# A token-mixing scan begun on half of its key channels, in a fused cross-attention and RWKV kernel

**Trace summary.** The page is one execution under the profiler, slowest core; times in us unless marked ns, Lnnn a source line. Parts: engine busy times, 40 slices in busy tenths (PEclk is TensorE's granted clock), DMA queues, the critical chain, the costliest instruction groups (busy, mean ns, idle before and its releaser), DMA issues.

```text
span 151.0 us, 2797 instructions; the slowest of 8 cores (148.1 to 151.0 us)
## 1 busy us (share of the span) xinstructions
PE 142.4 (94%) x1063; PEld 118.3 (78%) x1063; DVE 98.0 (65%) x243; ACT 74.7 (49%) x190; POOL 38.9 (26%) x58
## 2 busy tenths in 40 slices
PE   7999999999989969999999799999899999999991
PEld 7988785777778759888877699999759356888881
DVE  0386867787844075875766666359999993457813
ACT  3131625856953068977765965172400942019510
POOL 1001930000000410052002003924399978000000
PEclk9999999999999999999999999999999999999999
DMA  3899999999999899999999763000000000000001
GB/s 104 230 275 338 226 106 253 334 362 314 296 197 166 272 348 326 309 325 324 348 349 341 289 265 143 0 0 0 4 4 0 0 0 0 4 0 0 0 0 54
DMA packets 6433, 26.08 MB, mean 173 GB/s; under 512 B 700, under 2 KB 1256, under 8 KB 5140
## 3 DMA queue, kind: packets, MB, share of 16 engines
q1 hardware_dynamic: 6420, 25.90, 56.6%
HBM read 25.70 MB, written 0.20 MB: 172 GB/s over the span
## 4 chain that ended last, share of the span: by engine, by line
PE 54%; issue 22%; DMA 7%; POOL 6%; DVE 5%; ACT 4%; SPq 1%; DVEq 0%; ACTq 0%; POOLq 0%
PE PS L593 9%; PE PS L536 9%; DMA arena<-in_hk 7%; PE PS L644 4%; PE PS L630 4%; POOL v_w_lo L1207 4%; PE PS L364 4%; PE PS L366 3%; PE PS L365 3%; PE PS L576 3%; PE PS L729 3%; PE PS L653 3%; PE PS L713 2%; ACT L757 2%; POOL arena L1212 2%
## 5 line engine op out<-in xcount | busy, mean ns | idle before, releaser
L536 PEld LDWEIGHTS PS<-arena 128*128 128x128 f32 x128 | 16.3, 191 | 1.6 <-issue 0.3
L371 PE MATMUL PS<-arena 128*128 128x128 f32 x104 | 15.7, 307 | 1.0 <-POOL arena L1199 1.0
L371 PEld LDWEIGHTS PS<-arena 128*128 128x128 f32 x104 | 14.9, 220 | 2.0 <-POOL arena L1199 1.0
L536 PE MATMUL PS<-arena 128*128 128x100 f32 x128 | 16.2, 273 | 0.1
L1255 POOL TENSOR_TENSOR arena<-arena 128x400 f32<-128x400 f32 x15 | 15.1, 1052 | 4.3 <-ACT arena L906 3.3
L593 PE MATMUL PS<-arena 128*128 128x100 f32 x128 | 16.0, 274 | 0.0
L593 PEld LDWEIGHTS PS<-arena 128*128 128x128 f32 x128 | 15.7, 192 | 0.1
L1130 DVE TENSOR_TENSOR_SCAN arena<-PS,arena 128x400 f32<-128x400 f32 x16 | 15.6, 977 | 0.0
L774 ACT ACTIVATE arena<-arena 100x461 f32<-100x461 f32 x16 | 10.7, 672 | 6.4 <-DVE arena L971 6.4
L1048 DVE TENSOR_TENSOR down_w_lo<-arena,down_w_hi 128x512 fp32r<-128x512 f32 x16 | 11.0, 687 | 0.5 <-ACT down_w_hi L829 0.4
L1212 POOL TENSOR_TENSOR arena<-arena 100x512 f32<-100x512 f32 x2 | 2.5, 1261 | 30.9 <-DMA arena<-in_mlp_b 30.9
(11 more groups left out here) (186 smaller groups left out, 305.9 us busy)
## 6 DMA issues: line engine op xcount, KB each, us to landing
arena<-in_up_w SPq DMA_DIRECT2D x8, 512.0 KB, 21.3
arena<-in_down_w SPq DMA_DIRECT2D x8, 512.0 KB, 22.6
arena<-in_hk SPq DMA_DIRECT2D x4, 512.0 KB, 7.3
arena<-in_mix_w SPq DMA_DIRECT2D x1, 1280.0 KB, 19.4
arena<-in_v_w SPq DMA_DIRECT2D x2, 512.0 KB, 11.2
arena<-in_q_w SPq DMA_DIRECT2D x2, 512.0 KB, 13.0
arena<-in_out_w SPq DMA_DIRECT2D x1, 1024.0 KB, 20.7
arena<-in_Wv SPq DMA_DIRECT2D x1, 1024.0 KB, 20.9
```

The costliest lines, as they stand in the source:

```text
L371: pe.matmul(PS[:, b, 0:P], w, w, start=True, stop=True)
L536: mm = pe.matmul(PS[:, UP_BANKS + j % 4, 0:T], up_w[:, j, k, :], normed[:, k, :], start=(k == 0), stop=(k == KT - 1))
```

**Timings so far.**

- time before, median of 3: 153.44 us (151.25 to 169.62)
- time of the profiled execution: 152.8 us
- its span on the slowest core; all cores: 151.0 us; 148.1 to 151.0 us
- granted TensorE clock, mean, all cores: 0.998 to 1.0
- busy: PE, PEld, DVE, ACT, POOL: 94%, 78%, 65%, 49%, 26%
- first `outer` of the scan starts: 101.28 us
- receptance product of the last column ends: 124.74 us
- DMA in all: 26.08 MB

**Computes.**

```python
# cross-attention over 361 context rows + 100 latents, out projection + residual,
# rmsnorm, MLP of width 2048, residual                               -> x
xa = _ln(x, ln1_w, ln1_b)
sx = jnp.concatenate([state[:, i0 + 1][:, None], xa[:, :-1]], axis=1) - xa
xxx = xa + sx * maa_x
t = jnp.tanh(xxx @ maa_w1).reshape(B, L, 5, -1)
m = jnp.einsum('blfd,fdc->blfc', t, maa_w2)
mw, mk, mv, mr, mg = (m[:, :, j] for j in range(5))
xw = xa + sx * (maa_w + mw)          # xk, xv, xr, xg in the same way
w = time_decay + jnp.tanh(xw @ decay_w1) @ decay_w2
w = jnp.exp(-jnp.exp(w)).reshape(B, L, H, S)
r = (xr @ Wr.T).reshape(B, L, H, S)  # k, v with Wk, Wv; g = silu(xg @ Wg.T)
def step(s, inp):
    k_l, v_l, w_l, r_l = inp
    a = k_l[..., :, None] * v_l[..., None, :]
    out = jnp.einsum('bhs,bhst->bht', r_l, faaaa * a + s)
    return (a + w_l[..., None] * s, out)
y = group_norm(scan(step)) * gn_w + gn_b
x = x + y * g @ Wo.T
# ln2, shift, sigmoid(xr2 @ fWr.T) * (relu(xk2 @ fWk.T)**2 @ fWv.T), residual
```

**Change tried.**

- The first 12 of the 16 state columns are scanned in two halves: first key tiles 0 and 1 of columns 0 to 11, then key tiles 2 and 3 of the same columns, then columns 12 to 15 whole: 28 steps in place of 16. Each half has its own decay bank.
- Only tiles 0 and 1 of values, keys and decay are made ahead of the first step. Tiles 2 and 3, all of the receptance, the gate's first mix product and its factor product lie between the spreads.
- The factor products of value, key, decay and receptance each read only 32 rows of the weights and of the tanh, in four different row groups, and are released together. The constant part of a factor (`maa_*`) is a product of its own with a matrix of ones; for value, key and decay it is made ahead of the layer norm's turned output, where 4 of 11 `keep_warm` matmuls are taken out. `mix_w2` goes from five to three blocks of 512 columns.
- ScalarE writes the rounded values straight from PSUM (VectorE did it before), and splits of the channel mix's weights go behind this work on ScalarE and GpSimd.
- The products of the gate's bias with `Wo` are placed later, partly where `keep_warm` stood.
- The latents and the two bias rows are loaded ahead of `up_w` and `out_w` and no longer behind them.

Banks are given out anew to fit. The diff, cut to its core:

```diff
+        HALVES = (slice(0, 2), slice(2, 4))
+        STEPS = [(t, half) for half in range(2) for t in range(HALVED)] + [(t, 2) for t in range(HALVED, RS)]
+        BY_VECTOR = [(RS - 1, 2)]
+        BY_POOL = [step for step in STEPS if step not in BY_VECTOR]
...
-            for n in range(MT // 2):
-                sp.dma_start(up_w[:, 2 * n:2 * n + 2, :, :].rearrange("p j k c -> p (j k c)"), piece("up_w", n)).then_inc(up_in[n // 2], 16)
-
-            sp.wait_ge(q_full_s, KT)
-            sp.dma_start(flat(out_w), d["out_w"]).then_inc(ow_in, 16)
             sp.dma_start(x_tok[0:T, :], d["x"]).then_inc(x_in, 16)
             sp.dma_start(xb_att[0:T, :], d["out_b"].to_broadcast([T, C])).then_inc(x_in, 16)
             sp.dma_start(xb_mlp[0:T, :], d["mlp_b2"].to_broadcast([T, C])).then_inc(x_in, 16)
+            for n in range(MT // 2):
+                sp.dma_start(up_w[:, 2 * n:2 * n + 2, :, :].rearrange("p j k c -> p (j k c)"), piece("up_w", n)).then_inc(up_in[n // 2], 16)
+
+            sp.wait_ge(q_full_s, KT)
+            sp.dma_start(flat(out_w), d["out_w"]).then_inc(ow_in, 16)
...
-            keep_warm(11, 7, ident)
+            def factor_at(f, m):
+                return PS[:, MIXF_BANKS[f], m * T:(m + 1) * T]
+
+            def base_mix(f, m):
+
+                at = slice(f * MIX, (f + 1) * MIX)
+                pe.matmul(factor_at(f, m), mix_w2[at, 1, m * P:(m + 1) * P], mix_t[1][at, :], start=(m == 0), stop=False)
+
+            pe.wait_ge(l1_in["mix_w2"], 16)
+            pe.wait_ge(mixing_set, 1)
+            pe.wait_ge(up_scaled, MT)
+            pe.wait_ge(x1_done, 1)
+            for m in range(KT):
+                for f in (VAL, KEY, W):
+                    base_mix(f, m)
+            keep_warm(7, 7, ident)
             pe.wait_ge(scaled, 1)
             turn_normed()
-            keep_warm(3, 3, ident)
+            keep_warm(3, 0, ident)
...
+            def mix_products():
+
+                pe.wait_ge(mix_tanh, 1)
                 for m in range(KT):
-                    mm = pe.matmul(PS[:, MIXF_BANKS[f], m * T:(m + 1) * T], mix_w2[:, f, m * P:(m + 1) * P], mix_t[f // 3],
+                    base_mix(REC, m)
+                    for f in (VAL, KEY, W, REC):
+                        at = slice(f * MIX, (f + 1) * MIX)
+                        mm = pe.matmul(factor_at(f, m), mix_w2[at, 0, m * P:(m + 1) * P], mix_t[0][at, :], start=False,
+                                       stop=(m == KT - 1))
+                mm.then_inc(mixf_full, 1)
+
+            def mix_gate():
+
+                pe.wait_ge(mix_tanh, 2)
+                for m in range(KT):
+                    mm = pe.matmul(factor_at(GATE, m), mix_w2[:, 2, m * P:(m + 1) * P], mix_t[1],
                                    start=True, stop=True)
                 mm.then_inc(mixf_full, 1)
...
             mix_first(0)
-            mix_first(1)
-            for f in LERP_ORDER[:4]:
-                mix_product(f)
-
-            pe.wait_ge(mix_tanh, 2)
-            project(VAL, "Wv")
+            mix_products()
+
+            pe.wait_ge(l1_in["Wv"], 16)
+            for m in range(2):
+                for k in range(KT):
+                    if m == 0 and k % 2 == 0:
+                        pe.wait_ge(xf_done, k // 2 + 1)
+                    mm = pe.matmul(PS[:, PROJ_BANK[VAL], m * T:(m + 1) * T], l1_w["Wv"][:, k, m * P:(m + 1) * P],
+                                   xf[VAL][:, k, :], start=(k == 0), stop=(k == KT - 1))
+                mm.then_inc(proj_full, 1)
+
             pe.wait_ge(l1_in["dec_w1"], 16)
-            pe.wait_ge(xf_done, XF_ORDER.index(W) + 1)
+            pe.wait_ge(xf_done, 3)
             for k in range(KT):
                 mm = pe.matmul(PS[0:DEC, DEC1_BANK, 0:T], dec_w1[:, k, :], xf[W][:, k, :], start=(k == 0), stop=(k == KT - 1))
             mm.then_inc(dec1_full, 1)
-            project(KEY, "Wk", (0, 1))
+
+            pe.wait_ge(l1_in["Wk"], 16)
+            pe.wait_ge(xf_done, 4)
+            project(KEY, "Wk", 0)
+            project(KEY, "Wk", 1)
             pe.wait_ge(l1_in["dec_w2"], 16)
             pe.wait_ge(dec_tanh, 1)
-            for m in range(KT):
-                mm = pe.matmul(PS[:, DEC2_BANK, m * T:(m + 1) * T], dec_w2[:, m * P:(m + 1) * P], dec_t, start=True, stop=True)
-            mm.then_inc(dec2_full, 1)
-            project(KEY, "Wk", (2, 3))
-
-            def spread(t):
-
-                if t == 0:
+            decay_second(0)
+
...
+            def spread(n):
+
+                t, half = STEPS[n]
+                ms = tiles_of(half)
+                if n == 0:
                     pe.wait_ge(pick_done, VQ)
                     pe.wait_ge(v_lo, 1)
 
+                    pe.wait_ge(lerp_done, 5)
+                if n == HALVED:
+                    pe.wait_ge(v_lo, 2)
+                if n >= len(VB_BANKS):
+                    pe.wait_ge(a_done, n - len(VB_BANKS) + 1)
+                for part in (1, 0):
+                    mm = pe.matmul(PS[:, VB_BANKS[n % len(VB_BANKS)], ms.start * T:ms.stop * T], pick[:, t, :],
+                                   flat(v2[part][:, ms, :]), start=(part == 1), stop=(part == 0))
+                mm.then_inc(vb_full, 1)
+
...
+            spreads(0, 1, 2)
+            pe.wait_ge(l1_in["Wr"], 16)
+            pe.wait_ge(xf_pool, 1)
+
+            pe.wait_ge(dec_exp, 2)
+            project(REC, "Wr", 0)
+            spreads(3, 4)
+            project(REC, "Wr", 1)
+            spread(5)
+
+            pe.wait_ge(v_kept, 1)
+            project(VAL, "Wv", 2)
+            spreads(6, 7)
+            project(VAL, "Wv", 3)
             spread(8)
+
+            pe.wait_ge(k_kept, 1)
+            pe.wait_ge(ku_done, 2)
+            project(KEY, "Wk", 2)
+            spreads(9, 10)
+            project(KEY, "Wk", 3)
+            spread(11)
+            decay_second(1)
+            spread(12)
+
+            pe.wait_ge(v_kept, 2)
+            mix_first(1)
+            spreads(13, 14)
+
+            pe.wait_ge(r_kept, 1)
+            pe.wait_ge(rk_done, 1)
+            project(REC, "Wr", 2)
+            mix_gate()
+            spreads(15, 16)
+            project(REC, "Wr", 3)
+            spreads(17, 18)
             collect(0)
+            spread(19)
             collect(1)
+            spread(20)
+            pe.wait_ge(l1_in["Wg"], 16)
+
+            pe.wait_ge(xf_pool, 2)
+            project(GATE, "Wg", 0)
+            spreads(21, 22)
             collect(2)
+            project(GATE, "Wg", 1)
+            spreads(23, 24)
             collect(3)
+            collect(4)
+            project(GATE, "Wg", 2)
+            spread(25)
+            collect(5)
+            collect(6)
+            pe.wait_ge(rk_done, 2)
+            pe.wait_ge(r_kept, 2)
             pe.matmul(PS[:, RK_BANK, 0:N], const("rk_sum"), flat(rk), start=True, stop=True).then_inc(rk_full, 1)
             pe.matmul(PS[:, RK_BANK, 0:N], const("rk_sum"), flat(rk), start=True, stop=True).then_inc(rk_full, 1)
+            project(GATE, "Wg", 3)
+            spreads(26, 27)
+            for t in range(7, 14):
                 collect(t)
+            project_gate_bias(0, 0)
+            project_gate_bias(1, 0)
+            collect(14)
+            collect(15)
+            project_gate_bias(0, 1)
 
 
...
-            project_gate_bias(3)
-            keep_warm(2, 3, ident)
+            for half in range(2):
+                project_gate_bias(2, half)
+                project_gate_bias(3, half)
...
+            value_kept(0)
+            act.wait_ge(dec1_full, 1)
+            act.activation(dec_t[0:DEC, :], PS[0:DEC, DEC1_BANK, 0:T], ACT.Tanh).then_inc(dec_tanh, 1)
+            first_decay(0)
+            key_kept(0)
+            act.wait_ge(dec2_full, 1)
+            decays(0)
+            key_bonus(0)
+            receptance_kept(0)
+            value_kept(1)
+            key_kept(1)
+            act.wait_ge(dec2_full, 2)
+            decays(1)
+            first_decay(1)
+            key_bonus(1)
+            mix_tanh_of(1)
+            act.wait_ge(mixf_full, 2)
+            act.copy(gate_mix, bank(MIXF_BANKS[GATE])).then_inc(gate_mixed, 1)
+            receptance_kept(1)
             act.wait_ge(l1_in["fWr"], 16)
             for k in range(KT):
                 act.copy(fr_w[0][:, k, :], l1_w["fWr"][:, k, :]).then_inc(fw_hi, 1)
-            act.wait_ge(dec1_full, 1)
-            act.activation(dec_t[0:DEC, :], PS[0:DEC, DEC1_BANK, 0:T], ACT.Tanh).then_inc(dec_tanh, 1)
-            act.wait_ge(proj_full, KT)
-            act.copy(v32, bank(PROJ_BANK[VAL])).then_inc(v_kept, 1)
-
-            act.wait_ge(dec2_full, 1)
-            for m in range(KT):
-                act.activation(w_exp[:, m, :], PS[:, DEC2_BANK, m * T:(m + 1) * T], ACT.Exp,
-                               bias=col("decay", m)).then_inc(dec_exp, 1)
-            act.copy(bank(W_BANK)[:, :, 0:1],
-                     act_spare[:, 0:1].rearrange("p (a b) -> p a b", b=1).to_broadcast([P, KT, 1])).then_inc(w_done, 1)
```

(130 more changed lines are left out.)

173 lines of the change are left out of this document (66 added, 107 removed).

**Estimate beforehand.** The prediction took the scan's start and then VectorE's own work to set the end. Gains of 1.4 and 3.3 us, less 0.6 and 0.3, made 3.8: 149.6 us from 153.44, range 146.5 to 153.2.

**After the run.** Run time went up by 7.4%.

The changed kernel is slower. Its undisturbed executions take 1.074 times as long as those of the kernel before, with a 95% interval of 1.054 to 1.095; the fastest took 163.04 us, against 151.25 before. At 0.81 the kernel before takes 169.5 us.

What follows compares the result with a forecast made beforehand.

Steps and rivals of the forecast that it cites:

- An earlier start of the scan: Ahead of the scan: cheaper factor products and half the value and key projections moved under it; first outer product 5.5 us earlier.
- residual gain of 1.4: At the first residual: bias additions on GpSimd no longer wait for a late transfer; 1.4 us gained.
- net of 3.3 us: Scan start and scan together: what the earlier first outer product leaves after the longer scan; 3.3 us gained.
- the 2.0 of a longer scan: In the scan: twelve split columns add 1.2 us and the second part of the value split 0.8.
- the sum: Whole kernel: 1.4 + 3.3 - 0.6 - 0.3 = 3.8 us gained, or 149.6 us from 153.44.
- The turned rows: Turned layer norm output ahead of the scan: delayed by the base products by about 0.3 us.
- The cost of the split: In the scan: a half column costs 0.73 us against 1.36 whole, so twelve split columns add 1.2 us; value split 0.8.
- The step that failed: In the scan: VectorE's own work, without gaps, sets its end; the scan was taken as 25.5 us.
- slow case: Row groups do not overlap: 2.9 us less gain, and TensorE starves VectorE in the scan by another 2.5; 155.0 us.
- The loads: Before the first residual: transfers placed ahead free GpSimd's bias additions, which had held it until 53.53 us; 1.4 us gained.
- The tail: TensorE's end of kernel: four bias products ahead of the norm's spread make it some 0.6 us longer.
- Its 2.9 us: Ahead of the scan, without row group overlap: turned rows held back 2.1 us and factors save nothing; 2.9 us less gain.

**Why the prediction was wrong.**

The prediction was 149.6 us, 3.8 less than before; measured was 1.074 times the time before (163.04 us at the fastest, against 151.25). The main cause of the slowdown is the scan stage, from the first outer product to the start of the last receptance product. It grew by 8.0 us at full clock on every core that ran there (22.8 to 30.8). Most of this comes from TensorE's order, which puts the first collect, held by GpSimd, ahead of the spread that VectorE needs, and sets collects one by one: VectorE stood 4.6 us for spreads. With the collects moved behind the spreads, in fours, and the last two spreads ahead of the last gate projection, the stage shrank from 34.97 to 28.8 us at a clock of 0.81, and VectorE's waits from 8.7 to 2.9. The rest, some 3.4 us, is the price of the split itself with small delays; the prediction had 2.0 us for it. The second cause is the late out projection weights, up to 7.4 us on one core, the third the fallen clock, 3.0 us.

- **An earlier start of the scan: right, where the clock held.** The prediction put the first outer product at 95.8 us, 5.5 earlier, which leaves 4.1 beyond its residual gain of 1.4; its net of 3.3 us behind the 2.0 of a longer scan needs 5.3 beyond it. The two don't agree, and with 4.1 the sum would have been 2.6 us and not 3.8. On a core with full clock throughout the stage ahead of the scan shrank by 4.7 us (20.17 to 15.45), on the three whose clock fell by 1.6 to 1.8. The factor products were estimated at 1.8 us by analogy with the collects' column groups, and the 20 of them took 1.8 (85.04 to 86.84 us), where 16 of full height took 3.79. The turned rows came 0.5 us later than before, measured from the MLP's end (3.6 us in place of 3.1), and were put at 0.3. The Trainium skill, "TensorE: Matmul & The Clock Gate", section "Part 3: Packing small matmuls — row/col tiling", says that small matmuls placed on different tiles of the array run at the same time; for row groups the trace agrees, with 20 products in 1.8 us.
- **The cost of the split: right for a step, wrong for the stage.** A half step was put at 0.73 us; it measured 0.74 in the first nineteen where nothing stood beside it. The step that failed is the one which took VectorE's own work as the length of the scan, 25.5 us to the end of the last receptance product. That measured 32.2, or 30.8 to the product's start. The prediction had added up TensorE's work in that stage (26 us) and used it only for its slow case, at 2.5 us. TensorE was in fact busy 28.4 of 30.8 us, against 22.2 before. The prediction gave a collect its grouped price of 0.29 us, while seven of them stand alone or in pairs at 0.8 for each of five stands, 2.0 us more; the trace before had lone ones at 0.83 and 0.79. And it looked at no order: which instruction TensorE is held at, and by whom. GpSimd's gate work sits between the two halves of the columns and holds the first collect until 108.99 us.
- **The granted clock: not considered.** The sum took 1.0 throughout. In 23 of the 24 core traces of the kernels with the change's order in this stage (the changed kernel, and those with only the loads or only the collects mended) the clock fell to its lower level, 1.2 GHz, ahead of the scan, in five of them twice, first behind the base products. On cores otherwise at full clock that costs 3.0 us: the stage takes 18.4 to 18.6 us on three cores and 15.45 on the one whose clock held. The change had left TensorE idle for 0.9 us ahead of the base products, 0.4 ahead of the factor products and 1.0 behind them; before the change the idle times between the MLP's end and the value projection were 0.7 and 0.25 us, and the clock held on all eight cores. With the first and the last filled by unread matmuls it held on 18 of 24 cores in three kernels. That idle time is the cause is likely by this, and not shown to be all of it, as it still fell on 6, each time while the second group of unread matmuls ran.
- **The loads: wrong sign.** The prediction took 1.4 us from loading latents and biases early, because GpSimd's addition had waited for them. That wait did go (the additions now run at 26 to 36 us), but the residual came 0.1 us later to 0.5 us earlier on the two unhindered cores with full clock; 1.4 us was the wait of the one core that waited longest. The early loads pushed out_w, the weights of the out projection, back: 20.3 to 25.7 us from issue to landing in place of 15.4 to 20.7, and with the loads alone put back 14.7 to 21.5. On two cores at full clock TensorE stood 3.4 and 4.7 us for it, its clock fell to the lower level for a while, and the slower one had its residual 7.4 us later than before. The kernel's time is the slowest core's, so two are enough. That the loads alone lengthen the time at full clock was not measured; what is shown is the later landing and the wait.
- **The tail: right in sign, somewhat short.** Put at 0.6 us for bias products ahead of the norm's spread, it measured 1.0: 0.4 in the group norm, and 0.6 behind the last receptance product on VectorE, which took 1.37 us in place of 0.63.
- **The slow case had the wrong reason.** It needed row groups that don't overlap. They did overlap, and the kernel was slower all the same, beyond that case's 155.0 us. (Its 2.9 us do not follow from its own terms either: 2.1 of delay, with 0.3 of it already in the sum, and 2.0 not saved make 3.8.)

With collects, gaps and loads all mended the kernel took 0.994 of the time before at 0.81, where the changed kernel takes about 1.04 (175.4 to 176.2 us over 169.5), so the mends account for the loss at that clock; with the loads left as changed it took 0.998, so there collects and gaps do nearly all of it. The change, mended so, is a gain of about half a per cent there. At full clock four cores with all three mended spanned 146.4 to 149.4 us and ten of the kernel before 147.4 to 149.7: no loss, and too few to size a gain. Open is why three small transfers delay a larger one by some 5 us. That they are broadcasts of one row to 100 partitions was not tested.

**What to carry to other kernels.**

When work is moved under a loop that several engines share, adding up each engine's work isn't enough. Walk one in-order engine's list and ask at every instruction who releases it: a consumer's step placed ahead of a producer's stalls the whole ring. Keep small matmuls for different column groups next to each other, since one alone cost as much here as four together. Look for both in the trace of the kernel before: the held collect and the lone ones at 0.8 us were there already, and cost nothing as long as VectorE had columns spread ahead. And price an early load by what it pushes back in the queue, on the slowest core.

**What the runs showed of the hardware.**

Waits of TensorE of 0.9, 0.4 and 1.0 us between the MLP's end and the value projection, with matmuls between them, went with a fall of its clock to 1.2 GHz on 23 of 24 cores, where it stayed for 3 us or more; on five of them it fell twice, first behind the first wait. With waits of 0.7 and 0.25 us, before the change, it held on all eight. Which core escapes was not explained.

With all eight cores at work the same kernel was found at a mean granted clock of 1.00 on all cores, of about 0.82 on all, and with two cores of a die at 1.00 beside two at 0.82. What decides between them was not tested.

VectorE's last receptance product, two SBUF operands of 128x400, took 1.37 us when GpSimd's subtraction (four of them in 5.29 us, so 1.3 us each) had started 0.33 us ahead of it, and 0.63 when the GpSimd operation beside it was within 0.2 us of its end and the next started 0.16 us after VectorE's. After, core 6, timeline of both engines:

```profile
124.65 1.37 DVE L1273 TENSOR_TENSOR arena<-arena 128x400 f32<-128x400 f32 x1
...
124.32 5.29 POOL L1382 TENSOR_TENSOR fWr_lo<-arena,fWr_hi 128x512 fp32r<-128x512 f32 x4
```

Before, the same core:

```profile
121.89 0.63 DVE L1148 TENSOR_TENSOR arena<-arena 128x400 f32<-128x400 f32 x1
...
121.06 1.03 POOL L1255 TENSOR_TENSOR arena<-arena 128x400 f32<-128x400 f32 x1 [0.80 <-DVE arena L1130]
122.05 3.67 POOL L1258 TENSOR_TENSOR fWv_lo<-arena,fWv_hi 128x320 fp32r<-128x320 f32 x4
```

The Trainium skill, "SBUF — State Buffer", section "Who interferes with whom", says that a VectorE instruction with two SBUF inputs contends with a GpSimd instruction that reads SBUF, and that the issue order decides which of them is held up. The traces agree on VectorE's side: 1.37 us behind a GpSimd operation with 1.0 us to go, 0.63 behind one with 0.2 to go. Whether GpSimd was held up in the second case they do not show.
